# A state-space scan on one core: a fourth decay buffer with whole scans, products with C in pairs, and another order of work

## The diff under test

- `dec` has four buffers in place of three, so ScalarE writes all decays to SBUF, and `third_decays` and `last_decays` go. Of the shifted conv input one buffer is left in place of two; in the first two groups the odd steps use a part of `yz` for it.
- The third unit of the first half and the last units are scanned whole. The last scans, and the second part of the third unit of the second half, now have the decays and the input term both in SBUF.
- GpSimd multiplies the states of two units by C in one instruction, after both scans.
- VectorE does the gate product `yz` behind the third input term instead of behind the second.
- TensorE does the sums over states in pairs, with the projections between them in another order; those of units 6 and 7 move into the next step.
- The channels are permuted on the host, so that `dtx` is stored with one transfer in place of two. The small constants are loaded ahead of most of the modulation weights; the second half of `w_in` and `w_out` are loaded later.

```diff
-        xsh = sb("xsh", [P, 2, Q, 2, BG, HALO + S])
+        xsh = sb("xsh", [P, Q, 2, BG, HALO + S])
-        dec = sb("dec", [P, ND, NB, T])
+        dec = sb("dec", [P, QN, NB, T])
...
             def store_dtx(g, par, m, w):
-                for a in (0, 1):
-                    eng.dma_start(dtx_dram[m, w, a].rearrange("i j t -> j i t"),
-                                  dtx[:, w, a * T:(a + 1) * T]).then_inc(s_dts, 16)
+                eng.dma_start(dtx_dram[m, w].rearrange("a i j t -> (i j) a t"),
+                              dtx[:, w, :].rearrange("p (a t) -> p a t", a=2)).then_inc(s_dts, 16)
...
             def decays(g, par, m, k, n):
-                for j in range(NB // 2 if k == 1 and n == QN - 2 else NB):
+                for j in range(NB):
                     last = nc.scalar.activation(dec[:, n, j, :], rep[:, k, 0, j, :], ACT.Exp,
                                                 scale=a_neg[:, 2 * m + k, j, n:n + 1])
-                last.then_inc(s_dec, 1)
+                last.then_inc(s_dec_last if n == QN - 1 else s_dec, 1)
...
+            def scan_third(g, par, m):
...
+                v.tensor_tensor_scan(h[:, n, 0:half, :].rearrange("p c t -> p (c t)"),
+                                     dec[:, n, 0:half, :].rearrange("p c t -> p (c t)"), ps_dbu[:, 0:half * T], 0.0,
+                                     ALU.mult, ALU.add)
+                need(dve, s_dbu_third, NP * g + m + 1)
+                v.tensor_tensor_scan(h[:, n, half:NB, :].rearrange("p c t -> p (c t)"),
+                                     dec[:, n, half:NB, :].rearrange("p c t -> p (c t)"),
+                                     dbu_third[:, :, :].rearrange("p c t -> p (c t)"), 0.0,
+                                     ALU.mult, ALU.add).then_inc(s_scan, 1)
...
+                need(dve, s_dec_last, s + 1)
+                v.tensor_tensor_scan(h[:, n, :, :].rearrange("p c t -> p (c t)"),
+                                     dec[:, n, :, :].rearrange("p c t -> p (c t)"),
+                                     dbu[:, :, :].rearrange("p c t -> p (c t)"), 0.0,
+                                     ALU.mult, ALU.add).then_inc(s_scan, 1)
...
             def weight_states(g, par, m, i):
-                need(pool, s_scan, unit + 1)
-                nc.gpsimd.tensor_tensor(hb, hb, c_bc[:, par, n, :][:, None, :].to_broadcast([P, NB, T]),
-                                        ALU.mult).then_inc(s_hc, 1)
+                need(pool, s_scan, unit + 2)
+                nc.gpsimd.tensor_tensor(two, two, c_bc[:, par, n:n + 2, :][:, :, None, :].to_broadcast([P, 2, NB, T]),
+                                        ALU.mult).then_inc(s_hc, 2)
...
                 item(g, par, m, 0, last_input_term, 0)
                 item(g, par, m, 0, weight_states, 0)
-                item(g, par, m, 0, weight_states, 1)
                 item(g, par, m, 0, third_input_term)
-                for i in (2, 3):
-                    item(g, par, m, 0, weight_states, i)
+                item(g, par, m, 0, weight_states, 2)
                 item(g, par, m, 0, last_input_term, 1)
-                for i in (4, 5):
-                    item(g, par, m, 0, weight_states, i)
+                item(g, par, m, 0, weight_states, 4)
                 item(g, par, m, 2, make_xdt)
-                if not closes(g, m):
-                    item(g, par, m, 0, weight_states, 6)
```

More of the change, by code:

```diff
@@ L35, in mamba_block @@
 def mamba_block(nc, x, c_t, ln_g, ln_b, ada_wt, ada_b_col, in_wt, conv_w, conv_b, xproj_wt, dt_wt,
-                dt_b, a_log, d_param, out_wt, eye, eye_blocks, eye_taps, b_pick, out):
+                dt_b, a_log, d_param, out_wt, eye, eye_order, eye_blocks, eye_taps, b_pick, out):
     F32 = mybir.dt.float32
@@ L149, in mamba_block, with shifted, lent @@
         ada_w = [flat[:, j * 3 * D:(j + 1) * 3 * D]
-                 for flat in (h[:, :, :, :].rearrange("p a c t -> p (a c t)"),
+                 for flat in (yz[:, :, :, :].rearrange("p a c t -> p (a c t)"),
+                              h[:, :, :, :].rearrange("p a c t -> p (a c t)"),
                               dec[:, :, :, :].rearrange("p a c t -> p (a c t)"),
-                              u[:, :, :, :].rearrange("p a c t -> p (a c t)"),
-                              yz[:, :, :, :].rearrange("p a c t -> p (a c t)"))
+                              u[:, :, :, :].rearrange("p a c t -> p (a c t)"))
                  for j in range(flat.shape[1] // (3 * D))][0:KC]
+        xsh_lent = yz[:, :, :, :].rearrange("p a c t -> p (a c t)")[:, 2 * NC * T - Q * ROW:].rearrange(
+            "p (q a b t) -> p q a b t", q=Q, a=2, b=BG)
+        def shifted(g, m):
+            return xsh_lent if lent(g, m) else xsh
+        def lent(g, m):
+            return isinstance(g, int) and g <= 1 and m % 2 == 1
         rep_flat = rep[:, :, :, :, :].rearrange("p a c w t -> p (a c w t)")
@@ L223, in mamba_block @@
         s_dec = sem("decay_ready")
-        s_dec_third = sem("second_half_of_third_decay_ready")
-        s_dec_last = sem("half_of_last_decay_ready")
+        s_dec_last = sem("last_decay_ready")
         s_dbu = sem("input_term_ready")
@@ L229, in mamba_block @@
         s_scan = sem("states_ready")
-        s_scan_half = sem("first_half_of_third_states_ready")
         s_hc = sem("weighted_states_ready")
@@ L339, in spread @@
                 if w == 0:
-                    need(eng, s_dts, 64 * (NP * g + m + 1))
-                    need(eng, s_dec_last, 2 * s - 2)
+                    need(eng, s_dts, 32 * (NP * g + m + 1))
+                    need(eng, s_dec_last, s - 1)
                 else:
@@ L357, in load_shifted @@
                 M = NP * g + m
-                need(eng, s_cv, M - 1)
+                need(eng, s_cv, M - 1 if isinstance(M, int) and M <= 2 * NP else M)
                 need(eng, s_xst[m % 2], 16 * (NP // 2 * g + m // 2 + 1))
                 for j in range(TAPS):
-                    copy = xsh[j * CB:(j + 1) * CB, m % 2, :, :, :, :].rearrange("p q a b t -> p q (a b t)")
+                    copy = shifted(g, m)[j * CB:(j + 1) * CB, :, :, :, :].rearrange("p q a b t -> p q (a b t)")
                     eng.dma_start(copy[:, :, 0:ROW - j],
@@ L366, in _ @@
             small = [(ident[:, :], eye), (a_neg[:, :, :], a_log), (cw[:, :, :], conv_w), (eye4[:, :], eye_taps), (cb[:, :], conv_b),
-                     (dpar[:, :], d_param), (lng[:, :], ln_g), (lnb[:, :], ln_b), (adb[:, :], ada_b_col)]
+                     (dpar[:, :], d_param), (dbu[:, 0, 0:P], eye_order), (lng[:, :], ln_g), (lnb[:, :], ln_b), (adb[:, :], ada_b_col)]
             assert len(small) == SMALL
@@ L372, in _ @@
                     load_x(0)
-            for dst, src in small:
-                eng.dma_start(dst, src).then_inc(s_small, 16)
+                    for dst, src in small:
+                        eng.dma_start(dst, src).then_inc(s_small, 16)
             in_rows = in_wt.rearrange("(k p) e -> p k e", p=P)
@@ L387, in step @@
                     load_residual(g, par)
+                item(g, par, m, 1, spread, 0, 0)
                 if opens(g, m):
                     load_shifted(1, 1, 2)
-                item(g, par, m, 1, spread, 0, 0)
                 item(g, par, m, 1, spread, 0, 1)
@@ L406, in step @@
                     store_out(g - 2, par)
+                if begins(g) and m == 1:
+                    eng.dma_start(w_out[:, :, :], out_wt.rearrange("(k p) e -> p k e", p=P)).then_inc(s_wout, 16)
             def fill():
                 load_x(1)
+                eng.dma_start(w_in[:, :, DI:2 * DI], in_rows[:, :, DI:2 * DI]).then_inc(s_win[1], 16)
                 store_conv_input(0, 0, 0)
@@ L490, in convolve @@
                             ps_cv[q * CB:(q + 1) * CB, a * T:(a + 1) * T].rearrange("p (b t) -> p b t", b=BG),
-                            taps[:, 2 * m + a, q, :], xsh[:, m % 2, q, a, :, 0:S], start=True, stop=True)
+                            taps[:, 2 * m + a, q, :], shifted(g, m)[:, q, a, :, 0:S], start=True, stop=True)
                 last.then_inc(s_cv, 1)
@@ L652, in step @@
                 item(g, par, m, 0, in_proj_z, 0)
-                item(g, par, m, 0, skip, 0)
-                item(g, par, m, 0, sum_states, 0)
                 item(g, par, m, 0, in_proj_z, 1)
-                item(g, par, m, 0, sum_states, 1)
+                for i in (6, 7):
+                    item(g, par, m, -1, sum_states, i)
                 if not opens(g, m):
@@ L659, in step @@
                 item(g, par, m, 7, in_proj_x, 0)
-                item(g, par, m, 0, sum_states, 2)
                 item(g, par, m, 7, in_proj_x, 1)
+                item(g, par, m, 0, skip, 0)
+                for i in (0, 1):
+                    item(g, par, m, 0, sum_states, i)
                 if opens(g, m):
                     convolve(1, 1, 1)
-                    convolve(1, 1, 2)
-                item(g, par, m, 2, dt_proj)
+                else:
+                    item(g, par, m, 2, dt_proj)
```

(123 more changed lines are left out.)

4 lines of the change are left out of this document (removed).

## What the kernel has to compute

```python
ada = silu(c) @ ada_w.T + ada_b
shift, scale, gate = split(ada, 3)
xn = layernorm(x, ln_g, ln_b) * (1 + scale[:, None]) + shift[:, None]
x_in, z = split(xn @ in_proj_w.T, 2)                 # 1024 channels each
u = silu(causal_depthwise_conv(x_in, conv_w, 4) + conv_b)
dt_r, B, C = split(u @ x_proj_w.T, [64, 80])         # 64 + 16 + 16
dt = softplus(dt_r @ dt_proj_w.T + dt_proj_b)
A = -exp(A_log)                                      # 1024 x 16
# for each sequence, channel d and state n, over the 128 steps t
h = h * exp(dt[t] * A) + (dt[t] * u[t]) * B[t]
y[t] = sum_n h * C[t]
y = (y + u * D_param) * silu(z)
return x + gate[:, None] * (y @ out_proj_w.T)
```

## Baseline

| | |
|---|---|
| median of three runs | 3533.83 us |
| the profiled execution | 3534.6 us |
| its span | 3532.8 us |
| VectorE (DVE) busy | 3356.6 us, 95% |
| GpSimd (POOL) busy | 3305.0 us, 94% |
| TensorE (PE) busy | 2993.7 us, 85% |
| ScalarE (ACT) busy | 2914.5 us, 82% |
| mean granted TensorE clock | 0.926 |

### Its profile

One profiled execution on the slowest core, in us unless ns is written; L12 is line 12 of the kernel. 1 busy time (PEld: TensorE's weight loads), 2 busy tenths in 40 slices (PEclk: granted clock), 3 DMA queues, 4 the chain that ended last, 5 costly groups with the idle time before them and its releaser, 6 DMA issues.

```text
span 3532.8 us, 63707 instructions
## 1 busy us (share of the span) xinstructions
PE 2993.7 (85%) x19444; PEld 1921.4 (54%) x19444; DVE 3356.6 (95%) x2589; ACT 2914.5 (82%) x6446; POOL 3305.0 (94%) x1667
## 2 busy tenths in 40 slices
PE   7678888888888888888888888888888888889877
PEld 3345555555555555555555555555555555555545
DVE  0699999999999999999999999999999999999997
ACT  4788888888888888888888888888888888878775
POOL 0699999999999999999999999999999999999996
PEclk8789999999999999999999999999999999999988
DMA  8655556555556555555555556555555555555532
GB/s 248 173 164 172 180 167 177 173 170 173 180 167 177 172 172 173 179 167 176 178 166 173 180 167 176 173 173 172 179 167 176 174 171 173 180 155 172 159 117 72
DMA packets 277564, 601.38 MB, mean 170 GB/s; under 512 B 27025, under 2 KB 93841, under 8 KB 277234
## 3 DMA queue, kind: packets, MB, share of 16 engines
q1 hardware_dynamic: 277234, 597.27, 56.4%
HBM read 477.89 MB, written 119.28 MB: 169 GB/s over the span
## 4 chain that ended last, share of the span: by engine, by line
POOL 41%; issue 37%; DVE 14%; PE 3%; ACT 2%; DMA 1%; SPq 1%; POOLq 1%; DVEq 0%; ACTq 0%
POOL h L1191 27%; POOL dbu L1200 7%; DVE h L1061 5%; POOL dbu_third L1209 4%; POOL dtx L1216 4%; DVE ps_dbu L1042 3%; DVE h L1092 3%; DVE h L1080 2%; POOLq L250 1%; DMA xsh<-xs_rows 1%; DVE h L1077 1%; ACT dec L843 0%; PE ps_sum L558 0%; PE ps_zo L570 0%; PE ps_in L501 0%
## 5 line engine op out<-in xcount | busy, mean ns | idle before, releaser
L1191 POOL TENSOR_TENSOR h<-h,c_bc 128x1024 f32<-128x1024 f32 x1022 | 2403.5, 2361 | 91.2 <-DVE h L1061 76.4
L843 ACT ACTIVATE dec<-rep,a_neg 128x256 f32<-128x256 f32 x2816 | 1192.9, 495 | 215.7 <-DVE h L1061 213.0
L1061 DVE TENSOR_TENSOR_SCAN h<-dec,ps_dbu 128x1024 f32<-128x1024 f32 x512 | 1168.9, 2283 | 13.3
L558 PE MATMUL ps_sum<-h,fold 128*32 128x256 f32 x8192 | 689.1, 410 | 472.9 <-POOL h L1191 467.8
L1042 DVE TENSOR_TENSOR ps_dbu<-rep,ps_b 128x1024 f32<-128x1024 f32 (+1 forms) x768 | 875.6, 1140 | 30.2 <-DMA rep<-dtx_rows 3.8
L872 ACT ACTIVATE ps_dbu<-rep,a_neg 128x256 f32<-128x256 f32 x1024 | 446.1, 468 | 241.5 <-DVE h L1080 209.8
L538 PE MATMUL ps_zo<-xz,w_in 128*128 128x256 f32 x2048 | 641.7, 468 | 1.7 <-issue 1.6
L558 PEld LDWEIGHTS ps_sum<-h,fold 128*32 128x32 f32 x8192 | 164.8, 110 | 860.7 <-POOL h L1191 733.3
L1200 POOL TENSOR_TENSOR dbu<-rep,b_bc 128x1024 f32<-128x1024 f32 x256 | 604.8, 2363 | 3.4 <-DMA b_bc<-bc_rows 3.4
L1092 DVE TENSOR_TENSOR_SCAN h<-ps_dbu,dbu 128x512 f32<-128x512 f32 x512 | 593.4, 1200 | 3.4 <-ACT ps_dbu L872 2.8
L538 PEld LDWEIGHTS ps_zo<-xz,w_in 128*128 128x128 f32 x2048 | 457.1, 235 | 187.1 <-issue 115.0
(11 more groups left out here) (130 smaller groups left out, 2631.7 us busy)
## 6 DMA issues: line engine op xcount, KB each, us to landing
rep<-dtx_rows SPq DMA_DIRECT2D x512, 512.0 KB, 4.6
dtx_rows<-dtx SPq DMA_DIRECT2D x512, 128.0 KB
xs_rows<-xs SPq DMA_DIRECT2D x128, 262.0 KB, 2.3
xsh<-xs_rows SPq DMA_DIRECT2D x128, 262.0 KB, 3.4
xsh<-xs_rows SPq DMA_DIRECT2D x128, 261.5 KB, 4.3
xsh<-xs_rows SPq DMA_DIRECT2D x128, 261.0 KB, 5.1
xsh<-xs_rows SPq DMA_DIRECT2D x128, 260.5 KB, 5.8
x_ln<-x SPq DMA_DIRECT2D x32, 512.0 KB, 5.9
```

The source lines that it names most:

```text
L558: last = nc.tensor.matmul(ps_y[j * CB:(j + 1) * CB, a * T:(a + 1) * T], fold[:, :], h[:, i % NH, j, :], start=False, stop=(n == QN - 1))
L843: last = nc.scalar.activation(dec[:, n, j, :], rep[:, k, 0, j, :], ACT.Exp, scale=a_neg[:, 2 * m + k, j, n:n + 1])
L1061: v.tensor_tensor_scan(h[:, n, :, :].rearrange("p c t -> p (c t)"), dec[:, n, :, :].rearrange("p c t -> p (c t)"), ps_dbu[:, :], 0.0, ALU. ...
L1191: nc.gpsimd.tensor_tensor(hb, hb, c_bc[:, par, n, :][:, None, :].to_broadcast([P, NB, T]), ALU.mult).then_inc(s_hc, 1)
```

## On the chip

New time over old: 1.1432, so slower.

The changed kernel takes 4040.62 us (median of four runs, 4039.36 to 4041.56) against 3534.09 us (also four runs): 1.1432 times as long, 95% interval 1.1414 to 1.145. The profiled execution has a span of 4038.2 us. VectorE is busy 3889.0 us (96%), GpSimd 3586.7 us (89%), TensorE 3042.1 us (75%).

A forecast was written before the change was run, and what follows sets the result against it. VectorE and GpSimd were taken as full; GpSimd's 25.4 us plus 5.8 us of excluding scans made 31.2 us a step, 608 us more over 128. With the start's gain and lost pair fitting: 4150 us, range 3500 to 4300.

The forecast's parts named there:

- VectorE and GpSimd were both full: Each step of 26.45 us: both engines have no free time, GpSimd with 26.2 us of work before the change.
- two whole scans and a half would exclude GpSimd: VectorE scans reading both inputs from SBUF: they can't run at once with a GpSimd product, 5.8 us a step.
- The sum of 31.2 us a step: GpSimd's 25.4 us plus the scans' 5.8 us make a step, 4.75 us more, 608 us over 128 steps.
- The allowance for a poor fit of the pairs: GpSimd's paired products: some lost fitting was included in the 4150 us, with no separate size stated in the prediction.
- The fixed share that a pair saves: GpSimd's products with C: about 0.2 us of each instruction is fixed, and pairing takes four such shares away.
- The earlier start: Ahead of the steps: the first input term may come earlier than 102.95 us, bringing 10 us.
- holding back the sums over states costs nothing: Pairs delay TensorE's sums, but the next scan into a buffer comes over 1 us later, so no price was given.
- the other side of the forecast: Scans leave GpSimd room to read, VectorE keeps 26.3 us a step: 3510 us; faster by over 0.2% had chance 0.3.
- the chance of 0.6 for slower: Whole kernel: slower got 0.6, within 0.2% got 0.1, faster by over 0.2% got 0.3.

## Afterwards

### Why the prediction was right in its mechanism and too high in its sum

**The main cause.** The kernel became 506.5 us slower because three VectorE scans a step, two of 1024 elements and one of 512, came to read both the decays and the input term from SBUF, and such a scan and a GpSimd instruction that reads SBUF run only one after the other. With the decays put back in PSUM, and with them the halved scans and ScalarE's order, but the rest of the change kept, the kernel took 3621.09 us, 419.5 us less. With a single such scan of 512 elements in the kernel before, it took 3578.97 us against 3534.89. With the third input term made whole by VectorE, so that the scan of 512 elements with both inputs in SBUF is gone though VectorE computes more, one run of the changed kernel took 3802.79 us, 238 less. In the trace that scan of 512 elements grew from 1196 to 3925 ns; in the step read, it ended 1.07 us after the GpSimd product that it waited for. The time does not lie in waits for semaphores: from its first input term to the end VectorE stood idle for 80 us before the change and 66 after, while the durations of the scans that came to read only SBUF grew by 540 us, against 519 for the whole stretch. The Trainium skill, "SBUF — State Buffer", section "Who interferes with whom", states that a VectorE instruction with two SBUF inputs contends with a GpSimd instruction that reads SBUF, and it calls the port pair that the two engines share an exclusive lock. The trace agrees: a scan waited 2.83 us for a product, and a GpSimd instruction over 2 us for a scan, and in the step read none took more than the time it needs alone once the other had ended.

**The step that VectorE and GpSimd were both full** held, GpSimd a little less than said. The prediction put its work at 26.2 of 26.45 us; the trace before has it busy 25.75 us of a step, because back to back instructions overlap a little at their seams (two products of 2.37 us in a row took 4.67 at one place).

**The step that two whole scans and a half would exclude GpSimd, with 5.8 us** was right in kind and 0.4 us too large. Behind a GpSimd instruction the scans add 2.14, 2.15 and 1.07 us, 5.4 in all.

**The sum of 31.2 us a step**, GpSimd's work of 25.4 and the scans' 5.8, came out as 30.65 us in the step read. Apart from the scans GpSimd's own work was put too high: four pairs of 4.53 us, two input terms of 2.37, 1.07, 1.09 and 0.1 are 25.1 us, and less their overlaps at the seams 24.9. 24.9 + 5.4 = 30.2, and 0.42 us of the step stood empty (0.28 and 0.14). The whole span grew by 505.4 us with a start that was 13.3 us earlier, so a step grew by 518.7 / 128 = 4.05 us on average, where 4.75 was forecast; that is 90 of the 110 us between the predicted 4150 and the measured 4040.62.

**The allowance for a poor fit of the pairs** was some 18 us in the predicted time (3534 + 608 - 10 = 4132, rounded up to 4150) and should not have been there. With single products the changed kernel took 4047.4 us, 7 us more than with pairs and within the uncertainty of the two, so what matters is the sum of the excluding work, not the length of one instruction. The fixed share that a pair saves was also taken too high: two singles take 4.66 us, a pair 4.53, so 0.13 us against 0.2.

**The earlier start** was put at 10 us and measured 13.3 us (the first input term at 89.61 us instead of 102.95).

**That holding back the sums over states costs nothing** was wrong as a step, although it did not show, and that it did not show was luck. In the changed kernel VectorE waited only 5.7 us before the gate product; that the scans had made it late anyway is inferred, not measured by itself. Without the exclusion, with the decays back in PSUM, the same TensorE row made it wait 91.1 us there, and the kernel was 86 us slower than the one before. TensorE's new row, and not the pairs, cost the larger part of this: moving the second half of TensorE's transposes behind the projections for z took off 51 us (3569.81), while single products took off nothing (3623.0 us). So the other side of the forecast, 3510 us in case scans and products could run together, would have been missed by some 110 us. With the transposes moved 35 us remain (3569.81 against 3534.49), and 45 if the stretches from the first input term to the end are compared (3475.1 against 3429.9), as the start was earlier here. Of these, 31 us stand before the scan of the third unit, where VectorE waits for a sum (35.6 against 4.5 us idle); no run undid that wait, so which place of TensorE's row causes it stays open.

**The range** of 3500 to 4300 us and the chance of 0.6 for slower reflect that no row before could tell whether a scan, slower per element than VectorE's input term, would leave GpSimd room to read.

### What to carry to other kernels

Where VectorE and GpSimd are both full, count for each VectorE scan how many inputs lie in SBUF. With one input in PSUM the two engines ran side by side here; two made the scan a piece of GpSimd's row as well, and the step came near the sum of both (30.2 of 30.65 us), with the products in pairs or single. How other VectorE instructions fare was not measured. A kernel that writes an operand to PSUM although SBUF has room, at the price of an extra wait, may do it for this reason. And when a large cost is undone, look again for waits that it had covered: here the kernel was still 86 us slower, by a row that looked harmless.

### What the runs showed of the hardware

- The waiting of a blocked instruction is not shown as idle time before it. Its duration grows instead: from 1196 to 3925 ns for a scan of 512 elements, and from 1277 to 3214 ns for GpSimd's dt*u product in the run without the half input term on GpSimd. VectorE's busy share of 96% therefore hid some 540 us of waiting: the 384 scans with both inputs in SBUF took 784.7 + 502.4 us, and the same work 593.4 + 153.1 us before.
- `tensor_tensor_scan` with both inputs in SBUF and a GpSimd product shut each other out, though the scan takes nearly twice as long per element as the input term (2.28 against 1.23 us for 1024 elements). While GpSimd stood idle it was as fast with both inputs in SBUF (2.26 us) as with one in PSUM (2.28).
- With the decays back in PSUM, TensorE's granted clock was 1.00 in a busy stretch and 0.65 in the 7 us after a pause of 4.18 us; 16 matmuls then took 5.58 us in place of 3.72, and this came on top of the pause for whoever waited behind them.
